# The node mask of a graph layer moved from the values to the attention weights

### What is the reference?

```python
h = jnp.einsum('bni,di->bnd', x, W) + b
s1 = h @ a1
s2 = h @ a2
logits = s1[:, :, None] + s2[:, None, :] + att_b
att = jax.nn.sigmoid(logits) * adj
att = att * mask[:, :, None] * mask[:, None, :]
att = att / (jnp.sum(att, axis=-1, keepdims=True) + 1e-08)
h_new = jnp.einsum('bij,bjd->bid', att, h)
return h_new * mask[:, :, None]
...
x = _layernorm(x + _L3_gnn_ref(x, adj, nodemask, ...), axis=-1)
```

### What does the change do?

The values get only their bias and are written straight into the tile that TensorE reads; its 129th column is set to one once. The mask of the summed node is multiplied into the weights in the last attention product, as a scalar of each partition, for which the product is made one graph at a time. The factor 0.5 of that product is put into a halved mask, made once for all graphs, as is the squared mask. The piece on GpSimd and the masks of each quad go.

```diff
     "Pool": [
-        ... ("l2_transposes", 2), ("l3_values", 5), ("l2_norm", 4),
+        ... ("l2_transposes", 2), ("l2_norm", 4),
...
+            const(g_.memset(h3x[:, :, 128:129], 1.0))
...
-            def l3_values(q):
-                gp.wait_ge(S["hb3_r"], nth(q, 2, 2))
-                gp.wait_ge(S["mk_r"], nth(q, 1, 1))
-                g_.tensor_tensor(h3x[:, :, 0:128], hb3[:, :, :], mk[:, :].unsqueeze(2).to_broadcast([128, QUAD, 128]),
-                                 ALU.mult).then_inc(S["h3x_r"], 1)
-                g_.tensor_copy(h3x[:, :, 128:129], mk[:, :].unsqueeze(2)).then_inc(S["h3x_r"], 1)
...
             def l3_output(q, pair):
                 pe.wait_ge(S["att3_r"], nth(q, 1, 1))
                 if pair == 0:
-                    pe.wait_ge(S["h3x_r"], nth(q, 2, 2))
+                    pe.wait_ge(S["hb3_r"], nth(q, 2, 2))
...
+                v.tensor_scalar(nodes_half[:, :], nodeT[:, :], 0.5, None, ALU.mult).then_inc(S["nodes_d"], 1)
+                v.tensor_tensor(nodes2[:, :], nodeT[:, :], nodeT[:, :], ALU.mult).then_inc(S["nodes_d"], 1)
+                dve.wait_ge(S["nodes_d"], 2)
...
-            def l3_masks(q):
-                if later(q):
-                    dve.wait_ge(S["h3x_r"], nth(q, 2, 0))
-                v.tensor_copy(mk[:, :], nodeT[:, bass.ds(q * QUAD, QUAD)]).then_inc(S["mk_r"], 1)
-                dve.wait_ge(S["mk_r"], nth(q, 1, 1))
-                v.tensor_tensor(mk2[:, :], mk[:, :], mk[:, :], ALU.mult).then_inc(S["mks_r"], 1)
...
-                    dve.wait_ge(S["h3x_r"], nth(q, 2, 0))
+                    dve.wait_ge(S["u3_ps"], nth(q, 2, 0))
                 v.tensor_copy(e3[:, at, :], he3[:, :, 128:130]).then_inc(S["e3_r"], 1)
-                v.tensor_tensor(hb3[:, at, :], he3[:, :, 0:128], ... ALU.add).then_inc(S["hb3_r"], 1)
+                v.tensor_tensor(h3x[:, at, 0:128], he3[:, :, 0:128], ... ALU.add).then_inc(S["hb3_r"], 1)
...
-                v.scalar_tensor_tensor(att3[:, :, :], th3[:, :, :], 0.5, adjT[:, place(q):place(q, QUAD), :], ALU.mult, ALU.mult).then_inc(S["att3_r"], 1)
+                for g in graphs:
+                    node = QUAD * q + g
+                    last = v.scalar_tensor_tensor(att3[:, g, :], th3[:, g, :], nodes_half[:, node:node + 1], adjT[:, place(q, g), :], ALU.mult, ALU.mult)
+                last.then_inc(S["att3_r"], 1)
...
-                v.tensor_tensor(den3[:, :, 0], u3[:, :, 128], mk[:, at], ALU.mult).then_inc(S["f3_r"], 1)
+                v.tensor_tensor(den3[:, :, 0], u3[:, :, 128], nodeT[:, nodes], ALU.mult).then_inc(S["f3_r"], 1)
...
-                v.tensor_tensor(den3[:, :, 3], den3[:, :, 2], mk2[:, at], ALU.mult).then_inc(S["f3_r"], 1)
+                v.tensor_tensor(den3[:, :, 3], den3[:, :, 2], nodes2[:, nodes], ALU.mult).then_inc(S["f3_r"], 1)
```

More of the change, by code:

```diff
@@ L109 @@
     "Pool": [
-        ("l0_close", 1), ("l0_messages", 0), ("l1_norm", 2), ("l2_transposes", 2), ("l3_values", 5), ("l2_norm", 4),
+        ("l0_close", 1), ("l0_messages", 0), ("l1_norm", 2), ("l2_transposes", 2), ("l2_norm", 4),
         ("l0_distances", 0), ("l2_parts", 2), ("l2_round", 2), ("l3_norm", 5),
@@ L256, in build @@
         th3 = sb("th3", [128, QUAD, 128])
-        hb3 = sb("hb3", [128, QUAD, 128])
         h3x = sb("h3x", [128, QUAD, 129])
-        mk = sb("mk", [128, QUAD])
-        mk2 = sb("mk2", [128, QUAD])
+        nodes_half = sb("nodes_half", [128, GRAPHS])
+        nodes2 = sb("nodes2", [128, GRAPHS])
         loan = sb("loan", [128, 4, QUAD, 128])
@@ L267, in build @@
         res = sb("res", [128, QUAD, 128])
-        names = """w_in pool_c x_even_in x_odd_in adj_even_in adj_odd_in ident_in taps_in gates_in late_in eps_d root_d scale_d taps_d spread_d wa_d third_ps sum3_d third_d             mask_r h1_ps h1_r s_ps sa_r sb_r msg_ps msgb_r msg_r dist_ps ea_r hd_r sum_ps xs_r
+        names = """w_in pool_c x_even_in x_odd_in adj_even_in adj_odd_in ident_in taps_in gates_in late_in eps_d root_d scale_d taps_d spread_d wa_d third_ps sum3_d third_d nodes_d             mask_r h1_ps h1_r s_ps sa_r sb_r msg_ps msgb_r msg_r dist_ps ea_r hd_r sum_ps xs_r
             aT_r xn_ps xn_r c2_ps xcb_r xc_r ghn_ps r_ps r_r r1_r t_r z_ps z_r gin_ps u_r n_r d_r sT_r e_r y0_r
@@ L275, in build @@
             o2T_ps o2T_r wo_ps y2_r
-            x3_r x3T_ps x3T_r mk_r mks_r e3_r h3_ps hb3_r h3x_r
-            z3_ps l3_r th_r mn_r ab_r sg_r t3_r att3_r u3_ps f3_r y3_r res_r out_w""".split()
+            x3_r x3T_ps x3T_r e3_r h3_ps hb3_r             z3_ps l3_r th_r mn_r ab_r sg_r t3_r att3_r u3_ps f3_r y3_r res_r out_w""".split()
         S = {n: sem(n) for n in names}
@@ L284, in build @@
         FIRST_C = 6
-        POOL_C = 14
+        POOL_C = 15
         graphs = range(QUAD)
@@ L483, in l0_distances @@
                 g_.tensor_tensor(aT[:, :, :], ea[:, :, :], adjT[:, place(q):place(q, QUAD), :], ALU.mult).then_inc(S["aT_r"], 1)
-            def l3_values(q):
-                gp.wait_ge(S["hb3_r"], nth(q, 2, 2))
-                gp.wait_ge(S["mk_r"], nth(q, 1, 1))
-                g_.tensor_tensor(h3x[:, :, 0:128], hb3[:, :, :], mk[:, :].unsqueeze(2).to_broadcast([128, QUAD, 128]),
-                                 ALU.mult).then_inc(S["h3x_r"], 1)
-                g_.tensor_copy(h3x[:, :, 128:129], mk[:, :].unsqueeze(2)).then_inc(S["h3x_r"], 1)
             run("Pool", gp, dict(l0_messages=l0_messages, l1_norm=lambda q: root(1, q), l2_norm=lambda q: root(2, q),
                          l0_close=lambda q: root(0, q), l2_transposes=l2_transposes, l2_parts=l2_parts, l2_round=l2_round,
-                         l0_distances=l0_distances, l3_values=l3_values, l3_norm=lambda q: root(3, q)))
+                         l0_distances=l0_distances, l3_norm=lambda q: root(3, q)))
         @block.tensor
@@ L1190, in l3_values @@
                     dve.wait_ge(S["l3_r"], nth(q, 1, 0))
-                    dve.wait_ge(S["h3x_r"], nth(q, 2, 0))
+                    dve.wait_ge(S["u3_ps"], nth(q, 2, 0))
                 v.tensor_copy(e3[:, at, :], he3[:, :, 128:130]).then_inc(S["e3_r"], 1)
-                v.tensor_tensor(hb3[:, at, :], he3[:, :, 0:128], late[:, column(LATE, "b3")].unsqueeze(1).to_broadcast([128, 2, 128]), ALU.add).then_inc(S["hb3_r"], 1)
+                v.tensor_tensor(h3x[:, at, 0:128], he3[:, :, 0:128], late[:, column(LATE, "b3")].unsqueeze(1).to_broadcast([128, 2, 128]), ALU.add).then_inc(S["hb3_r"], 1)
             def l3_logits(q):
@@ L1210, in l3_att @@
                 dve.wait_ge(S["sg_r"], nth(q, 1, 1))
-                v.scalar_tensor_tensor(att3[:, :, :], th3[:, :, :], 0.5, adjT[:, place(q):place(q, QUAD), :], ALU.mult, ALU.mult).then_inc(S["att3_r"], 1)
+                for g in graphs:
+                    node = QUAD * q + g
+                    last = v.scalar_tensor_tensor(att3[:, g, :], th3[:, g, :], nodes_half[:, node:node + 1], adjT[:, place(q, g), :], ALU.mult, ALU.mult)
+                last.then_inc(S["att3_r"], 1)
             u3 = bI[:, :, :].rearrange("p g n -> p (g n)")[:, 0:2 * 129].rearrange("p (g e) -> p g e", g=2)
             def l3_output(q, pair):
-                at = slice(2 * pair, 2 * pair + 2)
+                nodes = slice(QUAD * q + 2 * pair, QUAD * q + 2 * pair + 2)
                 k = 4 * pair
                 dve.wait_ge(S["u3_ps"], nth(q, 2, pair + 1))
-                v.tensor_tensor(den3[:, :, 0], u3[:, :, 128], mk[:, at], ALU.mult).then_inc(S["f3_r"], 1)
+                v.tensor_tensor(den3[:, :, 0], u3[:, :, 128], nodeT[:, nodes], ALU.mult).then_inc(S["f3_r"], 1)
                 dve.wait_ge(S["f3_r"], nth(q, 8, k + 1))
@@ L1263, in _ @@
                 l2_transposes=lambda q: norm_apply(1, q, x2, y1, S["x2_r"]),
-                l2_project=l2_q, l3_transposes=lambda q: (norm_apply(2, q, x3, y2, S["x3_r"]), l3_masks(q)),
+                l2_project=l2_q, l3_transposes=lambda q: norm_apply(2, q, x3, y2, S["x3_r"]),
                 l0_mix=l0_mix, l0_apply=l0_apply,
```

### What does the profiler show before the change?

The page is one execution under the profiler, slowest core; times in us unless marked ns, Lnnn a source line. Parts: engine busy times, 40 slices in busy tenths (PEclk is TensorE's granted clock), DMA queues, the critical chain, the costliest instruction groups (busy, mean ns, idle before and its releaser), DMA issues.

```text
span 981.3 us, 18336 instructions
## 1 busy us (share of the span) xinstructions
PE 862.3 (88%) x6326; PEld 598.0 (61%) x6326; DVE 601.0 (61%) x1872; ACT 580.6 (59%) x1601; POOL 253.5 (26%) x307
## 2 busy tenths in 40 slices
PE   6887989899999999999999999999999997767542
PEld 4564647575757676766767676757576765544322
DVE  3335264646767585858676767667585858565453
ACT  1263747575767667676766675767666675734121
POOL 5102121221414050414141321414150513131010
PEclk7998999999999999999999999999999998868575
DMA  4000121212122112121212222122212030212000
GB/s 157 22 1 22 50 76 56 69 53 73 54 69 73 54 51 78 60 83 60 80 63 71 70 65 71 59 72 70 62 61 84 16 97 24 87 55 85 28 12 21
DMA packets 43275, 59.29 MB, mean 60 GB/s; under 512 B 4608, under 2 KB 29312, under 8 KB 43008
## 3 DMA queue, kind: packets, MB, share of 16 engines
q1 hardware_dynamic: 43040, 58.06, 18.0%
q10 hardware_dynamic: 144, 0.07, 0.0%
HBM read 40.94 MB, written 17.17 MB: 59 GB/s over the span
## 4 chain that ended last, share of the span: by engine, by line
PE 74%; DVE 15%; ACT 4%; issue 4%; DMA 2%; SPq 1%; POOL 0%; DVEq 0%; POOLq 0%; ACTq 0%
PE bankB L562 7%; PE bankC L573 7%; PE bankC L576 6%; PE bankD L501 3%; PE bankH L743 3%; PE bankH L501 2%; PE bankI L798 2%; DVE x L1052 2%; PE bankB L542 2%; PE bankF L729 2%; PE bankF L684 2%; PE bankA L587 2%; PE bankD L624 2%; DVE stats L1041 2%; PE bankG L729 2%
## 5 line engine op out<-in xcount | busy, mean ns | idle before, releaser
L446 POOL TENSOR_SCALAR ve<-mv 128x4 f32<-128x4 f32 x64 | 15.9, 248 | 529.9 <-DVE mv L1046 529.9
L894 ACT ACTIVATE p<-zl,nm 128x128 f32<-128x128 f32 x244 | 94.4, 393 | 21.8 <-DVE nm L1138 21.8
L573 PE MATMUL bankC<-hd,w2T 128*128 128x256 f32 x288 | 82.4, 393 | 0.0
L562 PE MATMUL bankB<-h,tap2T 128*128 128x256 f32 x256 | 77.9, 412 | 1.7 <-ACT ea L836 1.7
L1169 DVE RECIPROCAL rc<-bankH 128x8 f32<-128x8 f32 x61 | 12.6, 206 | 103.8 <-PE bankH L501 103.7
L884 ACT ACTIVATE zl<-bankD,h1e 128x128 f32<-128x128 f32 x244 | 69.8, 372 | 8.9 <-ACT p L894 8.2
L1138 DVE TENSOR_REDUCE nm<-zl 128x4 f32<-128x512 f32 x61 | 41.6, 681 | 51.8 <-ACT zl L884 51.7
L1160 DVE TENSOR_REDUCE nm<-bankF 128x4 f32<-128x512 f32 x64 | 44.2, 691 | 43.7 <-PE bankF L709 43.1
L448 POOL TENSOR_TENSOR rstd<-ve,half 128x4 f32<-128x4 f32 x64 | 68.3, 1067 | 5.3
L576 PE MATMUL bankC<-hd,w2T 128*128 128x256 f32 x256 | 69.0, 386 | 0.0
L468 POOL TENSOR_TENSOR pieces<-rest,pieces 128x512 bf16<-128x512 f32 x32 | 36.4, 1158 | 91.6 <-ACT pieces L947 91.6
(11 more groups left out here) (283 smaller groups left out, 2291.5 us busy)
## 6 DMA issues: line engine op xcount, KB each, us to landing
turn_qk<-pieces SPq DMA_DIRECT2D x32, 384.0 KB, 3.0
kst<-turn_qk SPq DMA_DIRECT2D x64, 192.0 KB
qst<-turn_qk SPq DMA_DIRECT2D x64, 192.0 KB
x0T<-in_x SPq DMA_DIRECT2D x16, 256.0 KB, 2.8
adjT<-in_adj SPq DMA_DIRECT2D x16, 256.0 KB, 3.1
out<-res SPq DMA_DIRECT2D x16, 256.0 KB, 3.3
kst<-turn_qk SPq DMA_DIRECT2D x32, 64.0 KB
qst<-turn_qk SPq DMA_DIRECT2D x32, 64.0 KB
```

Of the source, the lines that this page charges most:

```text
L562: last = mm(both, weights, h1[:, 1, :, j:j + HALF], start=j == 0, stop=j == PAIRS)
L573: last = mm(even, w2T[:, 2 * k, :], hd[:, 0, :, k:k + HALF], start=k == 0, stop=k == PAIRS)
L894: last = a_(p1s[lane(q, g)][:, h, :], zls[lane(q, g)][:, h, :], ACT.Exp, bias=nm1[:, g, h:h + 1], accum_out=den1[:, g, h:h + 1])
```

### How long did it take before?

| | |
|---|---|
| time, median of 3 runs | 979.68 us (978.86 to 982.91) |
| profiled execution, its own time | 983.03 us |
| its span | 981.3 us |
| TensorE matmul busy | 862.3 us (88%) |
| VectorE busy | 601.0 us (61%) |
| ScalarE busy | 580.6 us (59%) |
| GpSimd busy | 253.5 us (26%) |
| chain that ended last | TensorE 74%, VectorE 15%, ScalarE 4% |

### What was predicted before the run?

TensorE, busy 88%, was taken to bound most of the span. Longer waits (about 2.1 us) and set-up (0.3 us), partly hidden, summed to 1 to 2.4 us more: 981.0 us, 8 times in 10 between 976.5 and 985.0.

### What happened to the run time?

Change in run time: +0.71%.

The changed kernel took 985.93 us (median of 4 runs, 983.26 to 988.72), the kernel before 979.33 us beside it (978.86 to 982.91, 4 runs). The ratio is 1.0071, 95% interval 1.0042 to 1.0099: slower by about 7 us.

A forecast was written before the change was run, and what follows sets the result against it.

The forecast's parts named there:

- GpSimd's part lies off the path: GpSimd's masking product, 1039 ns and 325 ns a quad: removing it was taken not to shorten the path.
- the way to a faster kernel: GpSimd's freed 1.4 us a quad disturbs VectorE less, saving about 0.4 us in each of 16 steps; over 0.5% faster: 0.10.
- The extra 0.4 us of the four passes: Last attention product on VectorE: four passes, estimated 1.1 us, replace one of 692 ns; the steady state mostly absorbs the extra.
- five waits of TensorE: TensorE's waits for attention weights in filling and draining, 12.2 us together, grow by 0.4 us each, about 2.1 us.
- the 1 to 2.4 us: Whole kernel: the summed extra time, about 0.1 to 0.2%, with some of it hidden behind other waits.
- the set-up: Two set-up operations on VectorE, claimed to add some 0.3 us.

### Why was the prediction wrong?

The prediction was 981.0 us, within 0.5% of the kernel before; the measured time was 985.93 us, slower by 0.71% and outside its range of 976.5 to 985.0.

**The main cause.** Taking the mask off GpSimd let a later operation of GpSimd's list, its 1.28 us product for the first layer, start earlier in each step, on top of a small subtraction on VectorE. That subtraction then took 1.13 us in place of 0.20. TensorE, whose next product needs it, sat idle 0.28 us for it and began that product 0.45 us later than before. By this each of 11 steps of the steady state (in a step every engine works once through its list) grew from 52.34 to 52.79 us, some 4.9 us in all. With nothing but GpSimd's order changed in the kernel before, so that this collision occurs, it took 984.99 us against 978.85; with nothing but GpSimd's order changed in the changed kernel, so that it does not occur, that took 979.45 us, a ratio of 1.0000 (0.9987 to 1.0012). In all six kernels the longer step and the hold come and go together: 52.77 to 52.80 us in the three with it, 52.33 to 52.35 us in the three without.

**The step that failed: "GpSimd's part lies off the path".** The prediction took this from GpSimd's 32.7 us of idle time before the masking product, and from TensorE's last wait, which was for the weights. It was right of the masking product's own result, which nobody waited for. It was wrong of what its removal moves. The idle time was no sign of room in a step, for all of it lay before three quads, in draining. GpSimd's wait in the kernel before (us in total, times, longest):

```profile
POOL h3x L489 <- DVE hb L1193: 32.7, 3, 12.5
```

In the other 13 quads GpSimd went into the masking product without a wait for values, so the product held back what came after it. The prediction did see that later pieces on GpSimd would start earlier, but put this down only as the way to a faster kernel, disturbing VectorE less. The sign was the other: the masking product had lain over operations that were hardly held (a maximum with zero on VectorE went from 531 to 463 ns on average when it left), and what moved up lay over one that is held to its end and that TensorE waits for. The trace before had the two starts 0.73 us apart (563.73 and 564.46), while GpSimd was to lose 1.4 us ahead of the later one. So the collision could be read from the timeline of both engines side by side. The product in fact moved up by 0.93 us against the subtraction.

**The extra 0.4 us of the four passes: right for one quad, too small for the waits.** The prediction put the four passes at 1.1 us in place of 0.69, took the steady step to absorb them, and let five waits of TensorE, in filling and draining, grow by 0.4 us each, 2.1 us in all. The passes took 1.14 us, and the steady step did absorb them: with them kept and the collision removed it was 52.33 us. All five waits lay in draining, and they grew by 4.0 us, from 12.2 to 16.2: three by about 0.5 us each, and two by 1.1 and 1.4 us, where GpSimd held the fourth pass (the last section shows it). Some of it reaches the end: from the start of the last quad's weights to the end of the trace the changed kernel needs 13.04 us (981.5 less 968.46) where the one before needs 12.62 (981.3 less 968.68). In the medians it does not show: with the collision removed and the passes kept the kernel took 979.45 us, and with one pass in place of the four the changed kernel took 985.08 us in place of 985.93, within the scatter.

**What adds up.** The 4.9 us of the steady steps are most of the 6.6 us between the medians; the interval of the ratio, 4.1 to 9.7 us of 979.33, and that of the collision alone, 4.0 to 7.0 us of 978.85, hold them. For the rest there is only an estimate. Executions of one kernel differ with the mean clock granted to TensorE: the 19 of the kernel before reach from 983.74 us at 0.942 of the full clock to 975.89 us at 0.957, and a straight line through them falls by some 3.6 us for each 0.01. Against this line, each execution at its own clock, the changed kernel lies 6.8 us higher on average, the kernel before with the collision 5.3, the changed kernel with a single pass 5.3, the changed kernel without the collision 1.5, and that one with a single pass 0.9, each uncertain by 0.7 to 1.1 us. By this about 5.3 us belong to the collision and 1.5 us to the rest of the change, and these 1.5 us lie within the 1 to 2.4 us that the prediction had summed for the passes and the set-up. It is a reading made afterwards and not shown: no run held the clock fixed, the ten executions without the collision follow the line poorly (979.55 us at 0.950, 980.18 at 0.957), and whether an edit itself moves the clock is open.

### What carries over to other kernels?

Taking work off an engine that is not the limit is not free: the next items in its list move forward by the time saved, and what they overlap with then changes. Before such a change, lay the timelines of the two engines side by side in one steady step, shift the second by what goes, and look for an operation that the moved one now falls on and that the limiting engine waits for. If the order of a list can be changed, that may move the product onto an operation that the limiting engine does not wait for, as it did here (979.45 us in place of 985.93).

### What did the runs show of the hardware?

VectorE's small subtraction, both of whose inputs lie in SBUF, did not run while GpSimd's product of two SBUF tiles did: it took 1.13 us in place of 0.20, ending 0.05 us after GpSimd's end. The Trainium skill, in "SBUF — State Buffer", section "Who interferes with whom", says that a VectorE instruction with two SBUF inputs contends with a GpSimd instruction that reads SBUF; the same page, in "Summary: rules for kernel authors", says that the second of the two to issue is blocked until the first finishes. The trace agrees for this pair. It does not agree for every GpSimd instruction: in the kernel before the same subtraction took its 0.20 us in the midst of GpSimd's 1.04 us power of four columns, which reads two SBUF tiles too. The timeline of the kernel before:

```profile
563.45 1.04 POOL L448 TENSOR_TENSOR rstd<-ve,half 128x4 f32<-128x4 f32 x1
...
563.73 0.20 DVE L1066 TENSOR_TENSOR ej3w<-ejr,ej3w 128x16 bf16<-128x16 f32 x1
```

In the changed kernel the power lies over VectorE's other small subtraction, also of two SBUF tiles, which took its usual 0.18 us. The changed kernel's timeline:

```profile
564.27 1.04 POOL L447 TENSOR_TENSOR rstd<-ve,half 128x4 f32<-128x4 f32 x1
...
565.04 0.18 DVE L1056 TENSOR_TENSOR ejr<-h1e,ej3w 128x16 f32<-128x16 f32 x1
```

Cutting one pass into four also gives GpSimd places to step in between. Twice in the draining part GpSimd's 1.24 us products started during the third pass, and the fourth took 1.24 us. In the kernel before, GpSimd's product came at the end of the single pass, which took its usual 0.69 us. The timeline of the kernel before:

```profile
835.59 0.69 DVE L1211 SCALAR_TENSOR_TENSOR loan<-th,adjT 128x512 f32<-128x512 f32 x1
836.17 2.27 POOL L468 TENSOR_TENSOR pieces<-rest,pieces 128x512 bf16<-128x512 f32 x2 [4.62 <-ACT pieces L947]
```

The changed kernel's timeline:

```profile
838.89 2.04 DVE L1200 SCALAR_TENSOR_TENSOR loan<-th,nodes_half,adjT 128x128 f32<-128x128 f32 x4
839.47 2.48 POOL L467 TENSOR_TENSOR pieces<-rest,pieces 128x512 bf16<-128x512 f32 x2 [4.62 <-ACT pieces L938]
```

The four passes took 2.04 us here in place of 1.14.
